# Eight-bit heads unpacked in two GpSimd operations, the division one head later, and a reordered last tile

## The diff under test

Each byte-to-16-bit unpack of an even head becomes two operations on half of the keys each, one behind the bias of head u and one behind that of head u + 1; TensorE's count waits for both. The division of the tile before stands behind the maximum of head 9 and not of head 8. Behind the loop the last group is divided, turned and projected ahead of the ternary products, which follow one after another; the copies of ScalarE, the norms of VectorE and the stores of GpSimd are ordered accordingly.

```diff
@@ -44,7 +44,7 @@
 FILLERS = 4
 BIAS_AT = 9
 HALF_UNIT = 2.0 ** 24
-DIVIDE_AT = 8
+DIVIDE_AT = 9
 
 
 def build(nc, x, tok, ctx_in, w8, wq, bq, wkv, bkv, wp, bp, wt, bt, scratch, out):
@@ -458,17 +458,20 @@
 
             def unpack(t, u):
 
-                pair_turned(pool, t, u // 2)
-                if not (first_tile(t) and u < 2 * PT):
-                    pool.wait_ge(pv_done, count(*before(t, u, 2 * PT)))
-                g.tensor_copy(byteT[:, (u // 2) % PT, :, :, :],
-                              rawT[:, (u // 2) % PAIRS, 0:KT // 2, :].bitcast(U8).rearrange(
+                w, half_of = u // 2, u % 2
+                if half_of == 0:
+                    pair_turned(pool, t, w)
+                    if not (first_tile(t) and u < 2 * PT):
+                        pool.wait_ge(pv_done, count(*before(t, u, 2 * PT)))
+                part = slice(half_of * KT // 4, (half_of + 1) * KT // 4)
+                g.tensor_copy(byteT[:, w % PT, part, :, :],
+                              rawT[:, w % PAIRS, part, :].bitcast(U8).rearrange(
                                   "p b (q j) -> p b j q", j=2)).then_inc(unpacked, 1)
 
             def attention(t, k):
                 for u in range(H):
                     exp_bias(t, u)
-                    if u % 2 == 0 and not (first_tile(t) and u < UNPACK_LAG):
+                    if not (first_tile(t) and u < UNPACK_LAG):
                         unpack(*before(t, u, UNPACK_LAG))
                     if u == BIAS_AT:
                         g.tensor_tensor(xs[:, t, :], xs[:, t, :], bp_b[:, :], ALU.add).then_inc(x3b_ready, 1)
@@ -489,15 +492,12 @@
                     g.indirect_dma_start(out_rows, bass.IndirectOffsetOnAxis(ap=token_of[:, t:t + 1], axis=0),
                                          x4[:, t, :], None).then_inc(stored, 16)
 
-            for u in range(H - UNPACK_LAG, H, 2):
+            for u in range(H - UNPACK_LAG, H):
                 unpack(NT - 1, u)
-            fourth_root(0)
+            for g2 in range(NG):
+                fourth_root(g2)
             pool.wait_ge(ld_order, 16)
-            fourth_root(1)
-            fourth_root(2)
-            scatter_output(0)
-            fourth_root(3)
-            for g2 in range(1, NG):
+            for g2 in range(NG):
                 scatter_output(g2)
             pool.wait_ge(stored, 16 * NT)
 
@@ -644,11 +644,9 @@
             copy_att(0)
             copy_att(1)
             copy_att(2)
-            copy_h4(0)
-            copy_h4(1)
             copy_att(3)
-            copy_h4(2)
-            copy_h4(3)
+            for g in range(NG):
+                copy_h4(g)
 
         @block.vector
         def _(dve):
@@ -1016,16 +1014,15 @@
             dve.wait_ge(x3b_ready, NT)
             add_projection(0)
             add_projection(1)
+            divide(NT - 1, NT - 1)
             fourth_norm(0)
             add_projection(2)
             fourth_norm(1)
+            add_projection(3)
+            fourth_norm(2)
             add_ternary(0)
-            divide(NT - 1, NT - 1)
-            fourth_norm(2)
-            add_projection(3)
-            add_ternary(1)
             fourth_norm(3)
-            for g in range(2, NG):
+            for g in range(1, NG):
                 add_ternary(g)
 
         @block.tensor
@@ -1247,7 +1244,7 @@
             def weigh(t, k, u, fillers=True):
 
                 if u % 2 == 0:
-                    pe.wait_ge(unpacked, t * NP + u // 2 + 1)
+                    pe.wait_ge(unpacked, t * H + u + 2)
                 else:
                     pair_turned(pe, t, u // 2)
                 if u == 0 and k % NS == 0 and not first_tile(t):
@@ -1318,16 +1315,13 @@
             project(2)
             late_weigh(H - 2)
             late_weigh(H - 1)
+            att_turn(3)
             h4_turn(0)
-            ternary(0)
-            h4_turn(1)
-            att_turn(3)
             project(3)
-            ternary(1)
-            h4_turn(2)
-            h4_turn(3)
-            ternary(2)
-            ternary(3)
+            for g in range(NG):
+                ternary(g)
+                if g + 1 < NG:
+                    h4_turn(g + 1)
 
 
 # ---- launch ----
```

## The computation

```python
q, k = _fq_sym(q, axis=-1), _fq_sym(k, axis=-1)      # 16 heads of width 16
v = _fq_sym(v, axis=2)
attn = jnp.einsum('bhqd,bhkd->bhqk', q, k)
attn = jax.nn.softmax(attn.astype(jnp.float32), axis=-1)
attn = _fq_unsigned(attn, axis=-1)                   # to 0..255 of its row's maximum
out = jnp.einsum('bhqk,bhkd->bhqd', attn, v)
out = jnp.transpose(out, (0, 2, 1, 3)).reshape(B, N, C)
x = x + (out @ Wp + bp)
x = x + (jnp.einsum('bsi,oi->bso', _layernorm(x), ternary_quantize(weight)) + bias)
```

## Baseline

| | |
|---|---|
| median of 3 runs | 325.72 us (325.7 to 325.86) |
| profiled execution, own time | 325.78 us |
| its span in the profile | 323.8 us |
| busy in the span | VectorE 256.7 us, PE 221.7, ScalarE 205.8, GpSimd 163.1 |

### Profiler output for the unedited kernel

The page is one execution under the profiler, slowest core; times in us unless marked ns, Lnnn a source line. Parts: engine busy times, 40 slices in busy tenths (PEclk is TensorE's granted clock), DMA queues, the critical chain, the costliest instruction groups (busy, mean ns, idle before and its releaser), DMA issues.

```text
span 323.8 us, 6114 instructions
## 1 busy us (share of the span) xinstructions
PE 221.7 (68%) x2126; PEld 152.9 (47%) x2156; DVE 256.7 (79%) x387; ACT 205.8 (64%) x347; POOL 163.1 (50%) x284
## 2 busy tenths in 40 slices
PE   4993388595445946777777676777677777769670
PEld 4441266373233810255555455555455545558560
DVE  3362889969597698799998999999999999974750
ACT  1100023445586448799898999999999999992210
POOL 2260234557703001666655666666666565664634
PEclk9999559979557975599999999999999999999996
DMA  7934000009999349978997997988888888993011
GB/s 252 284 113 131 0 3 0 0 1 187 155 183 197 58 87 166 171 148 152 146 162 152 143 148 157 158 132 174 148 144 151 158 140 166 156 149 70 17 49 65
DMA packets 133806, 41.04 MB, mean 127 GB/s; under 512 B 126352, under 2 KB 132880, under 8 KB 133776
## 3 DMA queue, kind: packets, MB, share of 16 engines
q1 hardware_dynamic: 131680, 37.24, 64.0%
q0 software_dynamic: 768, 2.10, 1.8%
q10 hardware_dynamic: 1328, 1.32, 1.2%
HBM read 5.25 MB, written 2.10 MB: 23 GB/s over the span
## 4 chain that ended last, share of the span: by engine, by line
issue 31%; POOL 29%; DVE 17%; PE 11%; DMA 6%; ACT 4%; POOLq 0%; ACTq 0%; DVEq 0%
POOL gates L464 14%; POOL ebias L456 7%; PE ps L1218 4%; PE ps L1107 3%; DMA ksplit<-in_x 3%; POOL scratch L400 2%; POOL rstd L406 2%; DMA xs<-scratch 2%; POOL xs L474 2%; DVE nmax L948 1%; PE ps L1210 1%; POOL out L489 1%; DVE stats L917 1%; ACT ctx L627 1%; DVE xs L841 1%
## 5 line engine op out<-in xcount | busy, mean ns | idle before, releaser
L948 DVE TENSOR_REDUCE nmax<-ps 128x1 f32<-128x1024 f32 x128 | 153.1, 1222 | 9.7 <-PE ps L1236 7.6
L1236 PE MATMUL ps<-keysT,kv 128*128 128x512 bf16 x226 | 75.4, 409 | 47.6 <-ACT ctx L627 25.5
L627 ACT ACTIVATE ctx<-ps,ebias,qscale 128x1024 uint8<-128x1024 f32 x64 | 76.6, 1199 | 8.6 <-POOL ebias L456 7.0
L627 ACT ACTIVATE ctxT<-ps,ebias,qscale 128x1024 uint8<-128x1024 f32 x64 | 76.6, 1199 | 4.1 <-POOL ebias L456 2.7
L464 POOL CAST gates<-ksplit 128x1024 int16<-128x1024 uint8 x64 | 66.3, 1036 | 9.1 <-DMA ksplit<-ctxT 3.2
L456 POOL TENSOR_SCALAR ebias<-nmax,qscale 128x1 f32<-128x1 f32 x128 | 33.9, 264 | 63.0 <-DVE nmax L948 56.2
L1260 PEld LDWEIGHTS ps<-identb 128*128 128x128 bf16 x484 | 37.3, 99 | 29.1 <-issue 1.3
L1260 PE MATMUL ps<-identb 128*128 128x128 bf16 x484 | 47.3, 221 | 0.3 <-POOL gates L464 0.3
L1236 PEld LDWEIGHTS ps<-keysT,kv 128*128 128x128 bf16 x256 | 15.1, 99 | 59.9 <-ACT ctx L627 28.4
L520 ACT COPY hT<-ps 128x256 f32<-128x256 f32 x11 | 4.1, 372 | 46.6 <-PE ps L1099 46.6
L1267 PE MATMUL ps<-vals,gates 128*128 128x16 f16 x512 | 22.4, 170 | 0.0
(11 more groups left out here) (182 smaller groups left out, 332.6 us busy)
## 6 DMA issues: line engine op xcount, KB each, us to landing
keysT<-zeros SPq DMA_DIRECT2D x4, 512.0 KB, 8.2
ctx<-in_ctx SPq DMA_DIRECT2D x2, 512.0 KB, 4.8
ksplit<-in_x ACTq DMA_DIRECT2D x1, 1024.0 KB, 11.0
xs<-scratch SPq DMA_DIRECT2D x1, 1024.0 KB, 5.7
wkv_s<-in_L_xattn_Wkv SPq DMA_DIRECT2D x1, 512.0 KB, 8.0
ksplit<-ctx SPq DMA_TRANSPOSE x32, 3.7
ksplit<-ctxT SPq DMA_TRANSPOSE x32, 3.8
bkv_b<-in_L_xattn_bkv ACTq DMA_DIRECT2D x1, 256.0 KB, 11.3
```

What stands on the lines that cost most here:

```text
L627: a.activation(probs, s_in, ACT.Exp, bias=ebias[:, u % 4:u % 4 + 1], scale=qscale[:, t, u:u + 1], accum_out=lsum[:, t, u:u + 1]).then_inc( ...
L948: v.tensor_reduce(nmax[:, u % 4:u % 4 + 1], score_banks(k, u), AX.X, ALU.max, negate=True).then_inc(max_ready, 1)
L1236: last = m.matmul(ps[:, bank + b, :], qT[:, t, u // 2, :], keysT[:, u % 2, u // 2, 512 * b:512 * b + 512], start=True, stop=True)
```

## A guess before measuring

The prediction took VectorE to bound the loop. From 325.7 us it subtracted 5 us for the loop and 0.5 us for the end, giving 320.2 us, between 318.2 and 323.4.

## On the chip

Run time went down by 2.8%.

The changed kernel takes 317.14 us (median of 4 runs, 316.07 to 318.95) against 325.79 us for the kernel before in the same comparison: a ratio of 0.9723, 95% interval 0.9658 to 0.9787. That is 8.65 us less, faster than the lower bound of the forecast range (318.2 us).

The account below looks back on a forecast made before the run.

Parts of the forecast that it names:

- VectorE is the limit in the loop, at 1.22 us a maximum: Attention loop: 16 maxima at 1.22 us and the 0.42 us division make 19.9 of a tile's 20.80 us.
- The whole unpack holds back the next head's bias: GpSimd in the loop: the 1.04 us unpack delays the next head's bias, which began 0.09 us behind the unpack's end.
- A half costs near 0.6 us and then the bias no longer waits: GpSimd in the loop: bias and a half of near 0.6 us fit within one maximum of 1.22 us.
- 5 us of a possible 7: Loop gain: up to 0.9 us a tile, about 7 us for eight, counted as 5 for transpose waits and head 9's bias addition.
- The end gains 0.5 us: Behind the loop: last projection earlier, first store later, stores ending near 319.6 instead of 320.4 us; 0.5 us counted.
- The way to slower: Two halves each hold back a bias, delaying every head; later stores add 1 us; about 327.5 us, chance of slower 0.08.
- The store train: Kernel end: eight stores of 1.26 to 1.44 us run back to back after the first ternary addition, at about 308.7 us.

## Afterwards

### Why the prediction was wrong

**The main cause.** The attention loop went from 171.28 to 163.96 us because GpSimd no longer holds back the exponent's bias of every second head. The heads run in a ring over three score buffers: an exponential on ScalarE frees a buffer, TensorE writes scores, VectorE takes their maximum, GpSimd makes the bias, and ScalarE can do the exponential of that buffer. Before, GpSimd did a whole unpack of 1.04 us behind the bias of every even head, so the odd head's bias started 1.45 us behind the even one's and 0.36 us behind the end of its maximum, and ScalarE's starts were 1.267 us apart. With a half of 0.61 us behind each bias, a bias starts 0.10 us behind its maximum, and ScalarE's starts are 1.205 us apart: 15 x 0.062 = 0.9 us a tile. This is what an undelayed lap of the ring takes, 3.61 us for three heads, and hardly more than ScalarE's own pace of 1.19 us where a bias is ready early.

That this is a matter of place was shown by putting both halves behind the same bias in the changed kernel: the loop took 172.37 us. But the halves alone, with division and end as before, took only 3.2 us off the loop, and the division alone only 2.9 us; both take 7.3 us. The halves load GpSimd at head 9, where it also adds the projection's bias (0.73 us), and make a step of 0.5 us there. The division makes another in the kernel with the halves alone, 0.8 us, since it waits for the last weighing behind head 8. Moved to head 9, it waits for nothing and falls into the step that the bias addition makes anyway. With the bias addition moved away to head 3, ScalarE had two steps in a tile again (0.47 and 0.25 us) where it had one of 0.52, and the loop took 165.65 us.

**Point by point.**

- *VectorE is the limit in the loop, at 1.22 us a maximum.* This step failed. It gave a ceiling of 0.9 us a tile, and 1.02 us came (20.80 to 19.78). VectorE is not held to 1.22: where scores are waiting, a maximum starts 0.09 us before the one ahead of it ends, as in three that took 3.48 us together where three single ones would take 3.66. What is left at the end is the lap of the ring, 1.205 us a head, with ScalarE's 1.19 just under it. In the loop (197 to 279 us before, 197 to 276 after) VectorE and ScalarE were equally busy, 77.26 and 77.43 of 82 us and then 76.94 and 76.86 of 79 us, so the busy time could not tell them apart. The Trainium skill, in Perfetto Trace Analysis under Identifying the Most-Contended Engine, takes the engine with the highest occupancy as the one to work on; here that is a tie in the loop, and what the change shortened was a link on GpSimd, busy for 52.13 of the 82 us. On the overlap, VectorE: DVE Perf Modes, under Two Vector instructions with no wait between them, has the Trainium skill say that only a held instruction has to wait for all earlier ones to finish; the 0.09 us agree.

- *The whole unpack holds back the next head's bias, and so lengthens a loop of maximum, bias, exponential and scores over three buffers.* Right, and the main cause: 0.26 us for each odd head's bias (0.36 less 0.10).

- *A half costs near 0.6 us and then the bias no longer waits.* Right: 0.609 us in the mean, and GpSimd idles 0.25 to 0.30 us ahead of most biases. The whole and the half, 1.036 and 0.609 us, give 0.427 us for 512 elements more and 0.18 us of fixed cost. The Trainium skill's GPSIMD Engine Reference, Performance versus the Vector engine, has 1.03 cycles an element for loops bound by their ports; at the 1.2 GHz of that page this is an estimate of 0.44 us for 512 elements, and the trace agrees with 0.427.

- *5 us of a possible 7, since GpSimd still waits for transposes and head 9 also carries the bias addition.* This is the mis-sized term: the loop lost 7.3 us. GpSimd did wait for transposes in the loop, 4.7 us in seven waits, and two tiles were 0.5 us longer. But it had waited before too (2.5 us in four), and two tiles had been 0.5 us longer then; the six tiles from division to division lost 6.2 us, 1.03 us each, so these waits took nothing from the difference. The bias addition's delay was counted as a cost by itself, while it covers the division's: the step of 0.52 us stands where the division alone had made one of the same size before (1.79 less 1.267 us).

- *The end gains 0.5 us: the first store moves from 304.85 to about 308.7, and eight stores run back to back.* The gain was right in kind, somewhat small. Counted from the first projection's addition (295.09 before, 289.19 after), the first store moved from 9.8 to 14.2 us behind it, and the other seven followed it at 1.26 to 1.28 us, but for the second (1.70); the end came 0.79 us earlier, and also 0.79 us earlier when only the order behind the loop was changed. The store train was forecast to start 3.9 us later and to take 10.9 us; it started 4.5 us later and took 10.26 us. The two misses cancel, so that the end forecast from them (0.8 us earlier, of which 0.5 was counted) fits by luck.

- *The way to slower, two halves that each hold back a bias.* It did not happen with one half per bias, but for the step at head 9; with both halves behind one bias, the next bias was held back and the kernel took 327.11 us.

The forecast of 320.2 us took 5.5 us off, and 8.65 came: 2.3 of the missing 3.1 us lie in the loop and 0.3 in the end. The remaining half microsecond is within the scatter of the part ahead of the loop, whose length differed by 2.3 us (119.97 to 122.25) among eight profiles in which its code was the same.

### What to carry to other kernels

Where several engines pass each head on in a ring, read the distances between the starts of each engine's operations, not only its idle time: here gaps of 0.06 us a head had no bracket in the timeline and were worth 0.9 us in a tile of 16 heads. Then add up one lap of the ring, link by link: an engine can be busy all the time and the lap still be the limit, and a link on an engine with much idle time can be what lengthens it (0.26 us on GpSimd here). Cut work that an in-order engine does between two urgent small operations so that each piece fits into one period of the ring. Stalls of different engines that cannot be avoided may be put at the same place: here the ring paid 0.52 us for two that took 0.47 and 0.25 us apart. So parts of such a change are not to be priced singly and added.

### What the runs showed of the hardware

- ScalarE's read of the accumulator (0.19 us) costs no time of its own in the loop: the next exponential (1.20 us) starts 0.10 us before it ends, and where the bias is ready early the exponentials follow each other at 1.18 to 1.20 us.
- Maxima over 1024 scores on VectorE (1.22 us each) overlap by 0.09 us where the next scores are waiting: three took 3.48 us.
- The same 12 transposes behind the last head took 1.53 us in one run and 2.67 in another, after the same idle time of TensorE (1.10 us ahead of them, in the kernel before and in the one with only the end reordered). In the second run the granted clock was 0.66 in that stretch, so partly the lower of the two levels, 1.2 and 2.4 GHz; in the kernel before it was 1.00. The windows view of the run with only the end reordered (window in us, its length, busy time and count of PE, PEld, DVE, ACT and POOL, then the granted clock):

```profile
293.00:298.00 5.00, 4.95 (x28) 4.53 (x29) 0.25 (x1) 1.17 (x2) 2.71 (x3) 0.66 0.54 103
```

What made the clock fall there and not in the kernel before stays open.
